# Combining expert results inside both expert stages, and starting attention within the last expert blocks

## The diff under test

The first expert stage now merges its groups 0 to 11 on VectorE between its blocks, as the second did, from four buffers; groups 12 to 15 are weighed by ScalarE and added by GpSimd in the first three steps of `streams`. In both expert stages VectorE copies the rows of block n+2 before the product of block n, instead of those of n+1 at the head of the step. Group 0's moments, deviations, normalization, transposes and the first half of its query, key and value products are issued within the last blocks of the first expert stage, and the barrier behind that stage is gone. `num` has memory of its own.

```diff
@@ SyncE: one function for both stages; here what the first stage gets
+            def expert_loads(f):
+                block_of = load_block(f)
+                if f:
+                    sp.wait_ge(s_combined, NG)
...
+                for g in range(LAST):
+                    for v in range(XE):
+                        block_of(f * NBLK + LAST * XE + g * XE + v, v)
+                        if v == 2:
+                            merged(f, g, g)
...
-                if f == 0:
-                    fours(sp, 0, NBLK, load_block(0))
-                    sp.drain().then_inc(s_phase, 1)
-                    for u in range(2):
-                        sp.wait_ge(s_results[u], 16 * HALVES * (NBLK // 2 - u))
-                    pairs(sp, 0, NG, load_results)
@@ which groups are left to streams
+        def rest_of(m):
+            return {-2: (MERGED, MERGED + 1), -1: (MERGED + 2,), 0: (MERGED + 3,)}.get(m, ()) if isinstance(m, int) else ()
@@ GpSimd
-                        if ready and not (isinstance(m, int) and m in (-2, NG - 3)):
-                            combine(m + 3, 1 - u)
...
+                        for g in rest_of(m):
+                            combine(g)
...
-                phase_end(pool, 2 * f + 1)
-                pairs(pool, f * NBLK, (f + 1) * NBLK, results)
-                for u in range(2):
-                    pool.wait_ge(s_results[u], 16 * HALVES * (NBLK // 2 - u) * (f + 1))
-                phase_end(pool, 2 * f + 2)
+                phase_end(pool, f + 1)
+                pairs(pool, f * NBLK, (f + 1) * NBLK, results, XE, halfway=None if f else prepare)
+                if f:
+                    for u in range(2):
+                        pool.wait_ge(s_results[u], 16 * HALVES * (NBLK // 2 - u) * 2)
+                    phase_end(pool, 3)
@@ ScalarE, end of experts(f), and streams
+                if f == 0:
+                    norm_high(0)
                 step(n1 - 2, 0)
                 hi(n1 - 2, 0)
+                if f == 0:
+                    norm_evacuate(0)
...
-                if ready and not (isinstance(m, int) and m in (-2, NG - 3)):
-                    weigh(m + 3, 1 - u)
...
+                for g in rest_of(m):
+                    weigh(g)
@@ TensorE, end of experts(f)
+                if f == 0:
+                    pe.wait_ge(s_block_silu, n1 - 1)
+                    attention_transposes(0)
                 block_down(n1 - 3, 1, e[1])
+                if f == 0:
+                    for a in range(2):
+                        qkv_products(0, 0, a)
                 block_down(n1 - 2, 0, e[2])
...
             experts(0)
-            phase_end(pe, 2)
@@ VectorE, experts(f)
                 def step(n, v, ahead=True, merge=None):
                     u = v % 2
+                    block_low(n - 1, 1 - u)
                     if ahead:
-                        block_in(n + 1, (v + 1) % XE, n + 1 - n0)
+                        block_copy(n + 2, (v + 2) % XE)
+                    block_mult(n, u)
+                    if ahead:
+                        block_place((v + 2) % XE, n + 2 - n0)
                     if merge is not None:
-                        combine_last(*merge, 0)
-                    block_low(n - 1, 1 - u)
-                    block_mult(n, u)
-                    if merge is not None:
+                        combine_part(f, *merge, 0)
                         dve.drain()
-                        combine_last(*merge, 1)
+                        combine_part(f, *merge, 1)
...
+                for b in range(XE):
+                    step(n0 + (LAST + MERGED) * XE + 2 + b, (2 + b) % XE, ahead=b < XE - 1, merge=(MERGED, 0, b) if f else None)
+                    if f == 0 and b == 0:
+                        moments(1, 0)
+                    if f == 0 and b == 1:
+                        deviations(1, 1, 2)
...
-            combine_first(0)
-            moments(1, 0)
```

More of the change, by code:

```diff
@@ L181, in macaron @@
         ticket = sb("ticket", [P, ROWS_AHEAD])
-        Y = [reused("p (j k d) -> p j k d", j=NJ, k=K, d=D) for u in range(2)]
-        YL = [space[:, u * K * GT:(u + 1) * K * GT].rearrange("p (j k d) -> p j k d", j=NJ, k=K) for u in range(LAST)]
+        YL = [reused("p (j k d) -> p j k d", j=NJ, k=K, d=D) for u in range(LAST)]
         xa = sb("xa", [P, 2, NJ, D], F16)
@@ L270, in phase_end, with pairs @@
             eng.wait_ge(s_phase, PHASES * n)
-        def pairs(eng, first, last, step, tail=2, head=2):
+        def pairs(eng, first, last, step, tail=2, head=2, halfway=None):
             for n in range(first, first + head):
@@ L278, in pairs @@
                 step(i * 2 + (first + head + 1), 1)
+            if halfway is not None:
+                halfway()
             for n in range(last - tail, last):
@@ L405, in results, with store @@
                 return result[bass.ds(g * (GT * K), GT * K), :].rearrange("(p j k) d -> p j k d", p=P, k=K)
-            def load_results(g, u):
-                wait(sp, s_combined, g - 1)
-                sp.dma_start(Y[u], results(g)).then_inc(s_Y[u], 16)
             def load_last(g, u):
                 sp.dma_start(YL[u], results(g)).then_inc(s_YL[u], 16)
+            def store(g):
+                sp.wait_ge(s_combined, g + (NG + 1))
+                sp.dma_start(out[bass.ds(g * GT, GT), :].rearrange("(j p) d -> p j d", p=P), X3(g)).then_inc(s_stored, 16)
@@ new lines, in landed, with merged @@
+            def landed(f, g):
+                if not isinstance(g, int):
+                    sp.wait_ge(s_block_results, g * NJ + (f * NBLK + COMPLETE + 3))
+                    return
+                for u in range(2):
+                    sp.wait_ge(s_results[u], 16 * HALVES * (f * (NBLK // 2 - u) + COMPLETE // 2 + 1 - u + g * (NJ // 2)))
+            def merged(f, g, u):
+                landed(f, g)
+                load_last(g, u)
+                if f and (not isinstance(g, int) or g >= 2):
+                    store(g - 2)
@@ new lines, in expert_loads @@
+            def expert_loads(f):
+                block_of = load_block(f)
+                if f:
+                    sp.wait_ge(s_combined, NG)
+                for n in range(XE):
+                    block_of(f * NBLK + n, n)
+                with sp.Fori(0, LAST - 1) as i:
+                    for v in range(XE):
+                        block_of(i * XE + (f * NBLK + XE + v), v)
+                for g in range(LAST):
+                    for v in range(XE):
+                        block_of(f * NBLK + LAST * XE + g * XE + v, v)
+                        if v == 2:
+                            merged(f, g, g)
+                with sp.Fori(0, MERGED // LAST - 1) as i:
+                    for u in range(LAST):
+                        for v in range(XE):
+                            block_of(i * (LAST * XE) + (f * NBLK + 2 * LAST * XE + u * XE + v), v)
+                            if v == 2:
+                                merged(f, i * LAST + (LAST + u), u)
+                for g in range(MERGED, MERGED + 2):
+                    for v in range(XE):
+                        block_of(f * NBLK + LAST * XE + g * XE + v, v)
+                        if v == 2:
+                            merged(f, g, g % LAST)
+                if f:
+                    sp.drain().then_inc(s_phase, 1)
+                for g in range(MERGED + 2, NG):
+                    merged(f, g, g % LAST)
@@ L426, in _ @@
                     sp.wait_ge(s_scattered[v], scattered(f, v))
-                if f == 0:
-                    fours(sp, 0, NBLK, load_block(0))
-                    sp.drain().then_inc(s_phase, 1)
-                    for u in range(2):
-                        sp.wait_ge(s_results[u], 16 * HALVES * (NBLK // 2 - u))
-                    pairs(sp, 0, NG, load_results)
[L434 to L443, removed]
-                for u in range(2):
[L445 to L477, removed]
+                expert_loads(f)
             for g in range(NG - 2, NG):
@@ L583, in step @@
                             outer(m + 1, 1, 0)
-                        if ready:
+                        if ready and not (isinstance(m, int) and m == -2):
                             low(m + 2, xa[:, 1, :, :], 1, xa[:, 0, :, :], s_attn_high, s_attn_low)
@@ L1382, in experts @@
-                with dve.Fori(0, plain) as i:
+                        combine_part(f, *merge, 1)
+                for n in range(2):
+                    block_copy(n0 + n, n)
+                    block_place(n, n)
+                block_copy(n0 + 2, 2)
+                block_mult(n0, 0)
+                block_place(2, 2)
+                step(n0 + 1, 1)
+                with dve.Fori(0, LAST) as i:
                     for b in range(XE):
                         step(i * XE + (n0 + 2 + b), (2 + b) % XE)
[L1385 to L1391, removed]
+                with dve.Fori(0, MERGED // LAST) as i:
+                    for g in range(LAST):
+                        for b in range(XE):
```

(16 more changed lines are left out.)

62 lines of the change are left out of this document (25 added, 37 removed).

## The computation

```python
x = x + 0.5 * ffn(layernorm(x), ...)
x = x + attn(layernorm(x), ...)
x = x + 0.5 * ffn(layernorm(x), ...)

def ffn(x):                                   # 8 experts, 2 chosen for each token
    top_v, top_i = top_k(x @ gate_w, 2)
    combine = zeros(T, 8).at[arange(T)[:, None], top_i].add(softmax(top_v))
    d = einsum('tei,eih->teh', silu(x @ Wg[e]) * (x @ Wu[e]), Wd)   # 128 -> 352 -> 128
    return einsum('te,teh->th', combine, d) + silu(x @ Sg) * (x @ Su) @ Sd

def attn(x):                                  # 16 heads of 8, sequences run along axis 0 of (32, 256, 128)
    q, k, v = split(x @ W_attn + b_attn); q, k = elu(q) + 1, elu(k) + 1
    # for each step t: kv += outer(k, v); ksum += k; y = q.kv / (q.ksum + 1e-6)
    return y @ W_proj + b_proj
```

## Baseline

| | |
|---|---|
| time, median of 3 runs (lowest to highest) | 1232.82 us (1232.35 to 1232.91) |
| profiled execution: time, span | 1228.27 us, 1226.5 us |
| PE (TensorE matmul) busy | 1002.4 us, 82% |
| DVE (VectorE) busy | 901.5 us, 73% |
| POOL (GpSimd) busy | 839.6 us, 68% |
| ACT (ScalarE) busy | 649.2 us, 53% |
| memory traffic, mean over the span | 72 GB/s |

### Its profile

One profiled execution on the slowest core, in us unless ns is written; L12 is line 12 of the kernel. 1 busy time (PEld: TensorE's weight loads), 2 busy tenths in 40 slices (PEclk: granted clock), 3 DMA queues, 4 the chain that ended last, 5 costly groups with the idle time before them and its releaser, 6 DMA issues. The chain is left out here.

```text
span 1226.5 us, 31850 instructions
## 1 busy us (share of the span) xinstructions
PE 1002.4 (82%) x9014; PEld 744.1 (61%) x9015; DVE 901.5 (73%) x2403; ACT 649.2 (53%) x1402; POOL 839.6 (68%) x875
## 2 busy tenths in 40 slices
PE   2656666999999945888888888988874999999993
PEld 1434444888998943455555555555542788888882
DVE  6678783666666645788888888888874568888884
ACT  4557551555555533465666665655522455555552
POOL 4677773777777753557777877877645377777674
PEclk8799896999999977999999999999985899999996
DMA  9411112222222210101111001100002233444432
GB/s 277 111 52 50 49 60 82 79 82 78 80 78 81 71 44 31 35 21 40 40 40 34 34 34 52 34 20 23 21 24 79 63 97 118 125 126 127 142 119 71
DMA packets 68610, 86.64 MB, mean 71 GB/s; under 512 B 13004, under 2 KB 56209, under 8 KB 68558
## 3 DMA queue, kind: packets, MB, share of 16 engines
q1 hardware_dynamic: 51278, 52.15, 14.5%
q0 software_dynamic: 17280, 33.87, 8.4%
HBM read 44.74 MB, written 43.04 MB: 72 GB/s over the span
## 5 line engine op out<-in xcount | busy, mean ns | idle before, releaser
L547 POOL DMA_INDIRECT expert_results<-ey,eidx x284 | 288.6, 1016 | 71.2 <-issue 65.5
L536 POOL DMA_INDIRECT routed_rows<-row,idx x256 | 252.5, 986 | 73.5 <-issue 69.4
L726 ACT ACTIVATE esil<-PSUM 128x768 f32<-128x768 f32 x142 | 115.2, 811 | 245.6 <-PE PSUM L866 237.2
L864 PE MATMUL PSUM<-eT,WGU 128*128 128x256 f16 x852 | 234.8, 276 | 4.0 <-issue 1.4
L865 PE MATMUL PSUM<-eT,WGU 128*128 128x256 f16 x852 | 234.1, 275 | 0.0
L866 PE MATMUL PSUM<-eT,WGU 128*128 128x256 f16 x852 | 234.1, 275 | 0.0
L1202 DVE SCALAR_TENSOR_TENSOR ehT<-eh,ehT 128x768 f16<-128x768 f32 x142 | 136.1, 958 | 119.3 <-ACT ehT L731 119.3
L561 POOL TENSOR_TENSOR space<-qk,val 128x1152 f32<-128x1152 f32 x64 | 138.4, 2173 | 74.5 <-DVE shift L1252 51.1
L864 PE MATMUL PSUM<-WD,ehT 128*128 x852 | 164.5, 220 | 9.5 <-ACT ey L740 5.5
L865 PE MATMUL PSUM<-WD,ehT 128*128 x852 | 161.8, 221 | 0.0
L866 PE MATMUL PSUM<-WD,ehT 128*128 x852 | 161.3, 220 | 0.0
(11 more groups left out here) (215 smaller groups left out, 2297.4 us busy)
## 6 DMA issues: line engine op xcount, KB each, us to landing
xe<-routed_rows SPq DMA_DIRECT2D x142, 130.0 KB
space<-expert_results SPq DMA_DIRECT2D x32, 512.0 KB, 3.3
expert_results<-ey,eidx POOLq DMA_INDIRECT x284
X<-in_L_attn_x_dram SPq DMA_DIRECT2D x16, 256.0 KB, 4.3
routed_rows<-row,idx POOLq DMA_INDIRECT x256, 2.3
out_dram<-X SPq DMA_DIRECT2D x16, 256.0 KB
routed_rows<-pad_rows SPq DMA_DIRECT2D x24, 130.0 KB
space<-in_L_ffn_Wg_dram SPq DMA_DIRECT2D x1, 1408.0 KB, 8.5
```

The lines of the kernel that those rows point to most:

```text
L536: pool.indirect_dma_start(routed, bass.IndirectOffsetOnAxis(ap=idx[u][:, k, j:j + 1], axis=0), row[u][:, j, :], None).then_inc(s_scattered ...
L547: pool.indirect_dma_start(result, bass.IndirectOffsetOnAxis(ap=eidx[u][:, h:h + 1], axis=0), ey[u][:, h, :], None, bounds_check=K * T - 1, ...
L726: act.activation(esil[u][:, :], PSUM[:, 1536 * u:1536 * u + 768], ACT.Silu, scale=2.0 ** -(SX + SWT)).then_inc(s_block_silu, 1)
L864: pe.matmul(dst, a[0], b[0], start=start, stop=False)
```

## Measured

The edit saved 2.4% of the run time.

The changed kernel takes 1201.91 us (median of 4 runs, 1201.17 to 1203.24) against 1232.59 us for the kernel before in the same comparison: a ratio of 0.9761, with a 95% interval of 0.9736 to 0.9787. That is faster by about 31 us; the forecast was 1214 us. Its profiled execution took 1201.17 us (span 1199.4 us); that of before took 1228.27 us (span 1226.5 us), so that the two traces differ by 27.1 us.

The account below looks back on a forecast made before the run. The prediction took TensorE to bound the expert stages and VectorE attention, with the join's waits between them. Its terms, -27 + 5 + 9 - 5 - 1 = -19 us, gave 1214 us, range 1198 to 1226 us.

Parts of the forecast that it names:

- the join, 27 us removed and 5 given back, net -22: Between first expert stage and attention: 27 of 28.3 us waiting removed; group 0's preparation and four groups' weighing give back 5 us.
- merging slows about 50 blocks by 0.18 us, +9 us: First expert stage: merging twelve groups there slows about 50 blocks from 3.30 to 3.48 us each, +9 us.
- the row copy ahead of the product should hardly matter, -1 us: VectorE's block step: copying rows before the product gains only 1 us, since TensorE does not wait for the copies.
- 0.4 us for each of 12 attention steps, -5 us: Attention: each of 12 steps loses GpSimd's two additions, an estimated 0.4 us a step, -5 us.
- the strongest way to end slower, 0.35 us a block in both stages: Both expert stages: VectorE held up, down products late, some 45 us over 120 blocks, about 1240 us; chance of slower 0.05.

## Afterwards

### Why the prediction was right in its direction and short in its size

The forecast was 1214 us, faster, and the time was 1201.9 us. The main cause of what was measured is two things together. The join between the first expert stage and attention (from the last activation of an expert block to the first exponential) fell from 32.2 to 10.2 us. And copying the rows ahead of the product made merged blocks as fast as others, which took 11.4 us from the second expert stage and kept the merging that is new in the first one from costing about as much again. Tested alone on the kernel before, the earlier copy took it to 1218.2 us against 1229.3; put back alone in the changed kernel, the old order took that to 1228.0 us, so that nearly all of the gain was gone. That the forecast came as near as 12 us is in part luck: it took the join and attention for better than they were, and the merging and the order for worse.

**Step: the join, 27 us removed and 5 given back, net -22.** Right in mechanism, too large in size. The 27 us came from adding VectorE's wait of 10.3 us for the barrier and TensorE's of 18.0 us for group 0's rows. The two lines of the kernel before give the times:

```profile
454.31 0.35 DVE L1597 TENSOR_SCALAR row<-row 128x4 f32<-128x4 f32 x2 [10.34 <-POOLq L269]
465.96 1.01 PE L871 MATMUL PSUM<-ident,xa 128*128 128x128 f16 x8 [18.00 <-POOL xa L554]
```

VectorE waited from 443.97 to 454.31 us and TensorE from 447.96 to 465.96 us. The waits overlap by 6.3 us, which the sum counted twice, and together they cover 22.0 us. The join fell by just that, 22.0 us. Of this the preparation cost 2.8 us in the last blocks (231.1 us for the first expert stage without it, 233.9 with it), and attention's start lost 3.4 us (from the first exponential to the first reciprocal 28.2 us before, 31.6 after), 6.2 us where 5 were forecast, so the net is 15.8 us instead of 22. With the barrier put back alone the join was 6.5 us longer (16.7 us, the kernel 1206.2 us), and with the preparation taken out alone 10.0 us (20.2 us, the kernel 1208.0 us). That is 16.5 of the 22.0 us. The other 5.5 may belong to both together, or to the loading and adding of group 0's results, which stood behind the barrier before; no run separates these.

**Step: merging slows about 50 blocks by 0.18 us, +9 us.** This failed. I took the difference between the stages before, 3.48 against 3.30 us a block, as the price of merging. It was the price of merging under the old order of VectorE's queue. With that order in the changed kernel the first expert stage did take 246.4 us, 12.5 more; with the new one merging cost 0.8 us in the same stage (231.1 against 230.3 us without it).

**Step: the row copy ahead of the product should hardly matter, -1 us.** This is the step that failed most: against 1 us stand 11.4 us in the second stage, and 1.9 us in the first one, unmerged (232.2 us before, 230.3 with the new order alone). I argued that TensorE does not wait for the copies. The wait was there in another form. In merged blocks the copy ended 0.23 us (median) before TensorE's next transposes, against 1.30 us after, and the first matmul behind the read of the expert number came 0.17 us late, against 0.04 us. Without those reads the kernel before went from 1229.3 to 1211.4 us and that gap was gone, yet merged blocks still took 3.40 us against 3.20 us for the others, with the copy only 0.09 us ahead: the late copy then held TensorE directly. Only both together, the early copy and no reads, gave 3.2 us in merged blocks (1184.7 us). The other operations that the new order moves had room: in merged blocks before, the low parts ended at least 0.81 us ahead of their readers and the product 1.34 us. So the runs show the order to be the cause, and of what it moves only the copy was late; that TensorE's stream of instructions needs a head start to hide a register read is the reading that fits the four kernels (either order, with reads and without). The Trainium skill, "Advanced Engine Details and Errata", section "Sequencer Loop", says that engine instructions are pushed into a queue and wait there, while control instructions are executed by the sequencer itself. That agrees with the reading; no trace here shows the queue itself.

**Step: 0.4 us for each of 12 attention steps, -5 us.** This failed too. Attention and the second routing took 6.8 us more, not 5 less. The removed work had run in time in which both engines waited for VectorE or TensorE: with the same work put back on unused buffers the kernel took 1204.0 us, by its ratio (0.9769 against 0.9761) the same, and attention's steps took the same 414.5 us. Nor are all of the 6.8 us the change's. Three kernels with the old attention (the kernel before, the same with the new order alone, and the same without reads of expert numbers) took 487.0, 489.8 and 492.2 us for this part in their profiled executions; five with the new one (the changed kernel, and the same with the old order, with the barrier, without the preparation and without reads) took 491.2 to 494.1 us. That is about 3.4 us between the means, and the start accounts for it: 27.5 to 29.1 us to the first reciprocal with the old, 31.4 to 32.7 us with the new. The steps behind it alternate between 26.9 and 28.0 us in both. Single steps of 28.6 to 29.6 us occur in both too; in the changed kernel there are two of 29.1 us, each beside a stretch with a granted clock of 0.93 (525 to 550 and 700 to 725 us), and in the kernel before one of 28.6 us, beside the stretch of 0.93 from 825 to 850 us. Why the clock falls there is not settled; 14 filler matmuls in a step instead of 9 did not cure it (1216.2 against 1196.4 us on the version that reads four expert numbers at once).

**Step: the strongest way to end slower, 0.35 us a block in both stages.** Its sum is wrong as it stands: 0.35 us over 120 blocks is 42 us, and with 27 us off that ends near 1248 us, not 1240. The early copy did not hold VectorE's work up, it freed TensorE. Merging did slow blocks, but under the old order only: with that order put back in the changed kernel both stages took 12.5 us longer. That the same diff held the cure for this is what I missed.

### What to carry to other kernels

Where an engine looks saturated, compare its work per item with the least that it needs: blocks of 3.2, 3.3 and 3.55 us all showed TensorE busy to nine tenths or more, and what made 3.55 us of 3.3 was a buffer freed 0.2 us ahead of its reuse instead of 1.3 us; the rest down to 3.2 was the reads of expert numbers. Before adding work to a helper engine's queue, move what the critical engine needs next to the earliest place at which its input is ready; here the added work then cost 0.8 us in a stage. And work that leaves an engine which waits anyway brings nothing, so read a wait list for who waits before counting the work as a gain.

### What the runs showed of the hardware

- A read of a register from a tile by TensorE's instruction stream costs time even in a stage in which its matmuls seem to run without a pause: on average 0.12 us a block when copies came in good time, 0.16 us when they were late. With copies in good time, 0.5 us of it fell on the block behind a turn of the loop and 0.06 to 0.08 us on each other block; without reads the turn cost 0.06 us at most. Four numbers in one instruction took 0.2 us in a block away from a turn.
- A loop body of 16 blocks on TensorE brought pauses at its turns, 3.19 us a block growing to 8.0 and 5.1 us (7.0 and 5.9, 8.1 and 5.4 at the two others), and 58 packets in the first instruction queue instead of 25 (0.95 MB instead of 0.41); it did so in the first expert stage only (35 packets from 200 to 450 us instead of 6), and why not in the second stays open. The packets are of 16 KB (0.95 MB over 58). The Trainium skill, "Runtime: NRT & Kernel Launch", section "Instruction fetch mechanics", says that code is fetched in blocks of 16 KiB and that a taken branch out of the loaded window stalls until the target's block is fetched; the packets' size and the place of the pauses agree.
- GpSimd's drain behind its last scatter took 2.63 us at the join, and could be left out: the outer products then began at 452.68 instead of 455.07 us, though the first exponential came no sooner behind the blocks.
- The granted clock between 450 and 475 us was 0.50 before the change and 0.80 after. Before, TensorE stood idle from 447.96 to 465.96 us and was busy for 6.00 us of the stretch; after, it was busy for 17.56 us. 0.50 is the lower of its two levels, 1.2 GHz.
